# Row maxima of attention folded into the score matmul: three parts of each maximum through DRAM into spare rows of the queries, minus ones in the keys

## The diff under test

The key operand gets three more rows of minus ones (rows 96 to 98), loaded once for each slot and once more for slot 0 after the feed-forward of layer 0, which uses its memory. The query operand gets the three parts of the maxima in the same rows: after mT, the sync engine's queue stores the 48 rows to DRAM and, when they have landed, loads them again as 3 rows of (head, query). The selection matmul and its operand go; the key matmul has 99 rows. The maxima jobs are packed so that mT comes one half step earlier, and before the first attention it comes ahead of the gate broadcasts.

```diff
+KQ = NPART * HD + 3
...
-                     [1, 2], [3], [4, 5], [6], [7, 8], [9], [10, 11], [], ["mT"], []]
+                     [1, 2], [3, 4], [5, 6], [7, 8], [9, 10], [11], [], ["mT"], [], []]
...
+    job("mT", 0, 0)
     for b in range(B):
         job("gb", 0, b)
-    job("mT", 0, 0)
...
-    ("msel", (KROWS, NH, P), BF16), ("wsel0", (KROWS, HC0, P), BF16),
+    ("minus", (3, 2, NH * S), BF16), ("wsel0", (KROWS, HC0, P), BF16),
...
+        max_rows = nc.dram_tensor("max_rows", [3 * NH, S], BF16).ap()
...
+            def minus_rows(q):
+                sp.dma_start(kT[NPART * HD:KQ, q, :, :].rearrange("p h s -> p (h s)"), dram["minus"][:, q, :])\
+                    .then_inc(minus_ready, 16)
+
+            def maxima_into_queries(L, b):
+                n = L * B + b
+                after(sp, "mT", (L, b))
+                sp.dma_start(max_rows, mT[0:3 * NH, slot(L, b), :]).then_inc(max_stored, 16)
+                sp.wait_ge(max_stored, 16 * (n + 1))
+                sp.dma_start(qT[NPART * HD:KQ, slot(L, b), :, :].rearrange("p h s -> p (h s)"),
+                             max_rows.rearrange("(s h) q -> s (h q)", s=3)).then_inc(max_rows_ready, 16)
...
+            for q in range(2):
+                minus_rows(q)
+            maxima_into_queries(0, 0)
             after_pe(sp, "mt", (1, 1))
             sp.wait_ge(gates_ready, 2)
             load("wgu0", wgu0)
             load("wd0", wd0)
 
+            for b in range(1, B):
+                maxima_into_queries(0, b)
+            maxima_into_queries(1, 0)
+
             after_pe(sp, "dn0", (1, HC0 - 1))
+            for b in (2, 3):
+                after(sp, "dn0", (b // 2,))
+            minus_rows(0)
             load("wbase1", wbase1)
             load("wa1", wa1)
+            maxima_into_queries(1, 1)
...
             for b in range(B):
+                if b and b + 1 < B:
+                    maxima_into_queries(1, b + 1)
                 sp.wait_ge(stats_ready, step_of(1, FFN, b) + 1)
...
                     if u == 0:
-                        need(pe, "maskT", "msel")
-                        after(pe, "mT", (L, b))
+                        need(pe, "maskT")
+                        pe.wait_ge(minus_ready, 16 * (2 + L))
+                        pe.wait_ge(max_rows_ready, 16 * (L * B + b + 1))
...
-                            mm(o, kT[0:NPART * HD, slot(L, b), h * NKV[L] // NH, kc * P:(kc + 1) * P],
-                               qT[0:NPART * HD, slot(L, b), h, S - nq:S], start=False, stop=False,
-                               skip_group_check=True)
-                            last = mm(o, small["msel"][:, h, :], mT[:, slot(L, b), S - nq:S],
-                                      start=False, stop=i == 1, skip_group_check=True)
+                            last = mm(o, kT[0:KQ, slot(L, b), h * NKV[L] // NH, kc * P:(kc + 1) * P],
+                                      qT[0:KQ, slot(L, b), h, S - nq:S], start=False, stop=i == 1,
+                                      skip_group_check=True)
```

More of the change, by code:

```diff
@@ L567, in build @@
         small["wqkv1"], at = carve(arena, at, (DC, QKV[1]))
-        for name in ("msel", "wsel0", "rope", "maskT", "maskQ"):
+        for name in ("wsel0", "rope", "maskT", "maskQ"):
             (rows, *shape), dt = next((s, d) for n, s, d in INPUTS if n == name)
@@ L647, in build @@
         max_ready = sem("max_parts_ready")
+        max_stored, max_rows_ready = sem("max_rows_stored"), sem("max_rows_ready")
+        minus_ready = sem("minus_ready")
         diff_ready, sig_ready = sem("diff_ready"), sem("sig_ready")
@@ L773, in _ @@
                 load_wmod(1, i)
-            for name in ("maskQ", "msel", "maskT", "wo0", "wr0", "iota", "wsel0"):
+            for name in ("maskQ", "maskT", "wo0", "wr0", "iota", "wsel0"):
                 load_small(name)
@@ L1853, in constants @@
     c["maskT"] = tri.T.astype(bf)
[L1854 to L1857, removed]
+    c["minus"] = np.full((3, 2, NH * S), -1.0).astype(bf)
     row = np.arange(HC0 * P)
```

## The computation

```python
q, k, v = heads(h @ Wq.T, 16), heads(h @ Wk.T, NKV), heads(h @ Wv.T, NKV)   # head size 16
q, k = rope(q), rope(k)
scores = einsum("bhqd,bhkd->bhqk", q, k) * 16 ** -0.5
scores = where(causal, scores, -inf)
attn = softmax(scores, axis=-1)
out = einsum("bhqk,bhkd->bhqd", attn, v)
x = x + ga * (merge(out) @ Wo)
```

## Baseline

| | before |
|---|---|
| device time, median of 3 (lowest to highest) | 785.48 us (784.77 to 786.59) |
| the profiled execution: its time, its span | 786.29 us, 784.2 us |
| TensorE matmuls busy | 693.7 us (88%) |
| VectorE busy | 533.3 us (68%) |
| ScalarE busy | 324.6 us (41%) |
| GpSimd busy | 250.2 us (32%) |
| selection matmuls (L918) | 256, 54.3 us busy, 250 ns mean of one |
| key matmuls of the second pass (L915) | 256, 54.4 us busy, 250 ns mean of one |

### Its profile

How to read it: one execution, slowest core, us unless ns; L and a number is a source line. 1 busy time by engine, 2 the same in 40 slices (tenths; PEclk the granted TensorE clock), 3 DMA queues, 4 the chain that set the end, 5 groups by cost and what they waited for, 6 DMA issues and landing times. The chain is left out here.

```text
span 784.2 us, 13093 instructions
## 1 busy us (share of the span) xinstructions
PE 693.7 (88%) x4748; PEld 590.3 (75%) x4748; DVE 533.3 (68%) x1011; ACT 324.6 (41%) x544; POOL 250.2 (32%) x315
## 2 busy tenths in 40 slices
PE   3989999989999899999999999076885999999994
PEld 1548888968887677886888897065775999999993
DVE  5687897686665785686867866046953777777772
ACT  1444533345544437446465531042842333333330
POOL 5231220016443563334324300000012455464541
PEclk9979999999999999999999999568996999999998
DMA  8243000000000000004000002993355455655652
GB/s 290 61 193 144 1 2 1 1 1 1 1 1 1 1 0 2 1 21 183 1 14 2 15 15 72 248 325 142 152 228 187 128 178 145 188 158 165 184 138 68
DMA packets 20967, 71.73 MB, mean 91 GB/s; under 512 B 3622, under 2 KB 9126, under 8 KB 17306
## 3 DMA queue, kind: packets, MB, share of 16 engines
q0 software_dynamic: 7360, 28.64, 12.6%
q1 hardware_dynamic: 11050, 31.12, 10.8%
q10 hardware_dynamic: 2496, 11.14, 5.3%
HBM read 54.12 MB, written 17.83 MB: 92 GB/s over the span
## 5 line engine op out<-in xcount | busy, mean ns | idle before, releaser
L967 PE MATMUL psum<-hT_split,wgu_split 128*128 128x512 f32 x408 | 101.4, 398 | 1.6 <-issue 1.3
L1091 ACT ACTIVATE arena<-psum 96x1024 bf16<-96x1024 bf16 (+5 forms) x96 | 67.9, 738 | 49.2 <-PE psum L857 32.4
L967 PEld LDWEIGHTS psum<-hT_split,wgu_split 128*128 128x128 f32 x408 | 74.8, 188 | 17.4 <-issue 2.4
L1177 ACT ACTIVATE arena<-psum 128x768 f32<-128x768 f32 x64 | 51.7, 808 | 78.1 <-PE psum L918 78.1
L930 PE MATMUL psum<-arena 128*128 128x256 f32 x256 | 78.9, 390 | 1.7 <-ACT arena L1177 1.7
L1723 POOL DMA_INDIRECT lora_rows<-lora_rows_dram,block_lora_row x23 | 23.1, 1004 | 169.6 <-DMA lora_rows_dram<-lora_rows_out 97.6
L1067 PE MATMUL psum<-down_split,hidden_split 128*128 128x256 f32 x483 | 72.9, 291 | 0.0
L1788 POOL TENSOR_TENSOR wgu_split<-expert_weights,wgu_split 128x512 fp32r<-128x512 f32 (+1 forms) x34 | 43.7, 1288 | 89.8 <-ACT wgu_split L1213 89.8
L1454 DVE RECIPROCAL arena<-psum 64x256 f32<-64x256 f32 x32 | 56.3, 1759 | 15.9 <-PE psum L932 15.3
L1433 DVE TENSOR_REDUCE arena<-psum 128x2 f32<-128x512 f32 (+1 forms) x96 | 61.0, 680 | 6.7 <-PE psum L885 6.1
L1067 PEld LDWEIGHTS psum<-down_split,hidden_split 128*128 128x128 f32 x483 | 62.3, 191 | 0.0
(11 more groups left out here) (208 smaller groups left out, 1562.2 us busy)
## 6 DMA issues: line engine op xcount, KB each, us to landing
arena<-in_wb ACTq DMA_DIRECT2D x16, 448.0 KB, 15.3
base_rows_dram<-base_rows_out SPq DMA_DIRECT2D x16, 448.0 KB, 3.5
expert_weights<-in_wgu SPq DMA_DIRECT2D x1, 4224.0 KB, 13.7
lora_rows_dram<-lora_rows_out SPq DMA_DIRECT2D x8, 512.0 KB, 4.0
expert_weights<-in_wmod SPq DMA_DIRECT2D x6, 512.0 KB, 7.1
expert_weights<-in_wd SPq DMA_DIRECT2D x1, 2176.0 KB, 18.5
expert_weights<-in_wbase SPq DMA_DIRECT2D x1, 1792.0 KB, 7.7
arena<-in_wda ACTq DMA_DIRECT2D x1, 1792.0 KB, 33.5
```

The costliest lines, as they stand in the source:

```text
L967: last = mm(pb, wgs[:, n % 2, w, c, int(kind == "u"), :], hTs[:, d, c, :], start=t == 0, stop=t == len(terms) - 1)
L1091: nc.scalar.activation(dst, src, ACT.Copy).then_inc(done[kind], 1)
L1177: nc.scalar.activation(pr[:, n % 2, :], src, ACT.Exp, scale=SCALE).then_inc(done[kind], 1)
```

## Forecast, written ahead of the run

TensorE was taken to bound the kernel in attention. The terms summed as 785.5 - 21 + 10 + 5.5 + 6 = 786.0 us, set to 787 for a lower clock or slower small transfers; range 776 to 796 us.

## On the chip

Run time went up by 2.1%.

The changed kernel took 803.34 us (median of 4 runs, 802.17 to 805.75), the kernel before 786.04 us over the runs beside it. The ratio is 1.0209, with a 95% interval of 1.0151 to 1.0266: the change makes the kernel 17 us slower; whether that is more than 2%, the interval leaves open. The forecast was 787.0 us with a range of 776 to 796.

What follows compares the result with a forecast made beforehand.

Steps and rivals of the forecast that it cites:

- The removed work: Attention on TensorE: 256 selection matmuls go, 0.33 us in each of 64 units, saving 21 us in all.
- the key matmuls grow from 96 to 99 rows: Key matmuls in attention: three more rows at the same columns cost nothing.
- The round trip through DRAM: Between mT and a batch's first score matmul: 4.6 us long, waits of 0 to 3 us at six boundaries, 10 us.
- The packing of the maxima: Half steps with two maxima reductions: VectorE sets the pace, costing 1 us for each of six batches, 6 us.
- The third load of minus ones: Start of layer 1's attention: TensorE waits about 5.5 us for the load, with 1.9 us from issue to landing.
- The clock: After the new waits: a lower clock, or slower small transfers, would add; forecast set from 786.0 to 787 us.
- The other side: Attention: VectorE and ScalarE catch up in the waits, reductions no longer hold TensorE; ends at 775 us; faster given 0.36.

## Looking back

### Why the prediction was wrong

The prediction was about no change, 787.0 us, from a saving of 21 us on TensorE and three costs of 10, 5.5 and 6 us. The kernel took 803.34 us and before it 786.04 us. Two steps failed by most: the cost of packing the maxima, put at 6 us, was 11 us of waits together with what the missing matmuls brought on, and the lower clock, which shared 1 us with slower transfers, cost several.

**The main cause.** The saving is real, and it is more than eaten up by waits that the change puts into a stage where TensorE was the limit and hardly waited at all. Three measurements share out the 17 us. With the new order of jobs alone (maxima packed two to a half step, selection matmuls kept, nothing through DRAM) the kernel took 8.1 us more, 794.79 against 786.74. With the early wait for the third load of minus ones taken away, the changed kernel took 793.45 us, 9.9 us less than with it. What is left of the change, selection matmuls away and the trips through DRAM in, is the difference between 793.45 and 794.79 us: 1.3 us faster, within the noise, where the matmuls alone were worth 19. The trip was never taken out by itself; what it costs is read from the waits for it.

**The removed work, forecast 21 us: right within some 2 us.** Issuing the selection matmuls a second time in the kernel before cost 19.1 us, and in the trace of the changed kernel a unit of two heads is 0.36 us shorter. TensorE was the limit, as the prediction had it. That the key matmuls grow from 96 to 99 rows was forecast to cost nothing, and did: 0.11 us from start to start both times.

**The round trip through DRAM, forecast 4.6 us long and 10 us of waits: right in the sum of the waits, partly by luck.** From the transpose of the maxima (mT) to the first score matmul of the batch it was 4.4 us at 79.09, 5.6 us at 138.96 and 6.0 us at 463.21, and the waits for it came to 9.8 us. The two longest, 3.43 and 3.83 us, are above the 0 to 3 us that were forecast for each, and stand behind stores that took 2.45 and 3.1 us instead of 1.4; without these some 2.7 us less would have been waited for, by an estimate from these numbers. With the old packing, where mT comes a half step later, and without the early wait for the third load, they were 18.3 us. The Trainium skill, in the rules for kernel authors of "DMA: Bandwidth & Descriptors", advises to issue a transfer early and wait for it late, so that its fixed cost is covered; the trace agrees: the other work between mT and the scores covered 3.4 us of the trip at 79.09 and 2.2 us at 138.96, and the rest was waited for.

**The packing of the maxima, forecast 6 us: mechanism right, size too small.** The step that failed is "1 us for each of six batches". The waits for the reductions rose from 1.8 us to 13.0 us, 11 us. Each of the six batches has a wait of 1.48 us there, as at 75.19, and three have another, of 0.98 or 2.15 us, as at 70.35. I had counted on VectorE being slower by a little in each half step; but with three PSUM banks for maxima and two reductions of 0.68 us in each half step, the banks run out when VectorE has something longer ahead of the reductions: a reciprocal of 1.76 us before 75.19, rotary and copy work before 70.35. Not all of the 11 us is the packing. With the new order alone the waits rose by 8.1 us; the other 3 us come with the selection matmuls gone, as TensorE then reaches the full banks sooner (with the old packing and the selections gone they were 4.4 us). So some 3 of the 19 us saved went straight into waits for VectorE.

**The third load of minus ones, forecast 5.5 us: right in its mechanism, a little too small.** The idle time was 6.35 us, from an issue at 359.12 and 2.6 us to landing where 1.9 were taken. Taking the wait away gave 9.9 us. In the traces 6.5 us of that are at the start of layer 1 and 1.3 us in some 30 us behind it, where the changed kernel had half clock for a time (mean 0.63 in the 14 us from 355); 1.7 us are at the last boundary of the layer, where a store happened to land sooner.

**The clock, forecast 1 us together with slower transfers: this step was far too small.** The sentence "a lower clock after the new waits, or slower small transfers, would add, so I set 787" allowed 1 us for both. Before, the granted clock was 1.00 from 62 us to the end of attention; after, five stretches behind waits of 2.07 to 6.35 us had half clock for part of their time, at most 13.7 us of loss. That a wait can bring it is shown at two places: when TensorE ran spare matmuls through the waits of 3.4 and 3.8 us before the last batches, the clock there stayed at 1.00, while all three profiled kernels without them had half clock behind both. These batches were 1.9 and 2.2 us shorter, 0.5 us of each by stores that landed sooner, so 1.3 and 1.7 us go with the clock. At the start of layer 1 it isn't shown: with the order of jobs alone changed there was half clock from 360 to 364 us (mean 0.57) and no wait above 0.5 us before it. The section "HAM oscillation — how this bites in real kernels" of the Trainium skill's page "TensorE: Matmul & The Clock Gate" tells of a kernel whose waits for DMA make TensorE fall back to its slow clock time and again. The trace agrees for the waits before the last batches: there a wait in a stage bound by TensorE cost more than its length. The waits of 1.0 us for the same DMA had no half clock behind them.

In the sum, measured terms put for forecast ones: 786.0 - 19.1 + 9.8 + 6.35 + 11.2 = 794.3 us. The waits for ScalarE before the matmuls with the values, 3.8 instead of 1.7 us, were no term of the forecast and make it 796.4. The 7 us that are missing to 803.34 lie inside the bound that the lower clock sets. The busy time of TensorE fits: it fell by 6.3 us where the removed matmuls are worth 19.1, so by this estimate the rest of its work took some 12.8 us longer, close to the 13.7. How much of the 7 us is clock for each boundary was not separated: the fill at the start of layer 1 won nothing, since TensorE there had other waits beside the slow clock, and over the whole kernel the fills moved the median by 2 us only, within its uncertainty.

**The other side.** The strongest way to a faster kernel was that VectorE and ScalarE catch up during the waits, so that the reductions no longer hold TensorE. They don't: the waits for the reductions come in the middle of a batch, 18 us or more after the wait at its start, and they are there in every batch (12.3 us with the third load's wait gone). Those for ScalarE rose by 2.1 us.

### What to carry to other kernels

A matmul taken out of a stage that TensorE bounds is worth its full distance, but so is every microsecond for which TensorE then stands still; before work is traded for a transfer, count the work between the producer and the first consumer, and compare it with the whole chain of copy, store, wait and load. When jobs are moved forward to win that time, look at the engine that empties the PSUM banks in those half steps, not at its mean load: the new order cost 8 us with the same instructions. And a semaphore that counts several loads makes the first user wait for the last of them: a batch that reads only the untouched slot needs no wait for the reload of the other, and that one line gave 9.9 us, 6.5 of them at the wait itself.

### What the runs showed of the hardware

A store of 24 KB from 48 partitions to DRAM landed in 1.4 us in the median of eight, and 3.1 us at most; the load behind it let TensorE go 2.2 to 2.5 us after its issue. Waits of about 1 to 1.5 us left the granted clock at 1.00 (for instance at 75.19 and 83.45). Longer ones went either way, and not by their length: with the old packing of the maxima back, a wait of 3.60 us at 84.28 was followed by 6 us at a mean clock of 0.50, and one of 3.41 us at 118.93 by 6 us at 1.00. A wait of 2.07 us for ScalarE at 168.52 had 9 us with a mean of 0.62 around and behind it in the changed kernel, and the same wait at 165.96 in the kernel with the spare matmuls had 1.00. Half clock also came without a long wait: a mean of 0.57 from 360 to 364 us with only the order of jobs changed, where no wait was above 0.5 us. So what one wait costs can't be told from its length alone, and the same kernel differs from run to run: with the early wait for the third load gone it took 797.86 and 799.04 us at a mean clock of 0.940, and 790.29 to 790.53 us at 0.952 to 0.954. Work done for nothing can keep the clock up and shorten what follows: a batch with 28 spare matmuls in it was 1.9 us shorter than without, 1.3 us of that behind its first scores.
